# Map mix behind the first chunk's weighing, another order of the last two tiles' normalising, and a last chunk of its two real tiles

### What does this kernel compute?

```python
# layer 0 (in the kernel: pass 0, "weighted")
w = silu(edge_scalars @ fcW1) @ fcW2          # 192 weights for each edge
edge_feat = w * (f[edge_src] x edge_attr)     # by kinds: outA, outB, outC, outD
agg = segment_sum(edge_feat, edge_dst)
x = layernorm(x + cos(angle) * sc + sin(angle) * conv(agg))   # angle from agg @ W3
# layer 1 (pass 1): the same gather and sum without weights
m_agg = segment_sum(message(x[src], sh), dst)
x = layernorm(x + x + relu(m_agg mapped by W1..W5 and Ws, Wv))
```

### Which lines change?

1. `take_mix` on VectorE comes behind the weighing and the spread of chunk 0; TensorE's wait for it is moved out of `mix_maps` to the line after its call.
2. ScalarE closes a tile (`close_row`) once more in the tail of pass 0, before the loop over the tiles that are left, and that loop closes each tile itself, before the wait for the joined extra row.
3. The last chunk makes and uses the weights of one bank only (two tiles) and sums two tiles only, in both passes for the sum.

```diff
--- before.py
+++ after.py
@@ -46,6 +46,8 @@
 LAST_ROWS = EDGES - (REAL_TILES - 1) * P
 FRONT = (CH + 1) // 2
 SPAN = FRONT * P
+END_TILES = REAL_TILES - (NCH - 1) * CH
+assert END_TILES == 2
 
 G = 7
 ACT_ROWS = 3
@@ -488,6 +490,18 @@
         banks_of = [[0, 1], [4, 5], [6], [2, 3]]
         NB = len(banks_of)
 
+        def is_end(c):
+            return isinstance(c, int) and c == NCH - 1
+
+        def banks_in(c):
+            return 1 if is_end(c) else NB
+
+        def marks_in(c):
+            return banks_in(c) + 1 if is_end(c) else NB
+
+        def tiles_in(c):
+            return END_TILES if is_end(c) else CH
+
 
 
 
@@ -689,13 +703,15 @@
                 pe.wait_ge(hid_active, c + 1)
 
                 for banks, tiles in (((0, 1), (0, 4, 1, 5)), ((2, 3), (6, 2, 3))):
-                    if not (isinstance(c, int) and c == 0):
+                    if not (isinstance(c, int) and c == 0) and banks[0] < banks_in(c):
                         pe.wait_ge(w_used, (c - 1) * NB + (banks[1] + 1))
                     for k in tiles:
                         b = next(b for b in banks if k in banks_of[b])
                         j = banks_of[b].index(k)
                         part = slice(0, HID) if k < FRONT else slice(HID, 2 * HID)
                         at = k % FRONT * P
+                        if b >= banks_in(c):
+                            continue
                         mm = pe.matmul(w_banks[:, b, j * WNUM:(j + 1) * WNUM], hidden[part, at:at + P],
                                        keep["fc2"][part, :], start=True, stop=True)
                         if k == banks_of[b][-1]:
@@ -706,11 +722,11 @@
             pe.reg_mov(passes, 0)
             pe.reg_mov(extra, 0)
 
-            def sum_window(h, n, made, count):
+            def sum_window(h, n, made, count, tiles):
 
                 pe.wait_ge(window_added, n + 1)
                 pe.wait_ge(made, count)
-                rows = [(k, product[:, h % 2, k, :] if weighted else gathered[:, h, k, :]) for k in range(CH)]
+                rows = [(k, product[:, h % 2, k, :] if weighted else gathered[:, h, k, :]) for k in range(tiles)]
                 for k, row in rows:
                     mm = pe.matmul(window[:, 0:width], spread[:, h % 2, k, :], row,
                                    start=(k == 0), stop=row is rows[-1][1])
@@ -723,13 +739,13 @@
                     if takes_parts(c, p):
                         pe.wait_ge(fetch_copied, copies_until(j, p))
                 if weighted:
-                    sum_window(h, pe.snap(passes), w_used, (c + 1) * NB)
+                    sum_window(h, pe.snap(passes), w_used, c * NB + marks_in(c), tiles_in(c))
                 else:
-                    sum_window(h, pe.snap(passes), spread_ready, c + 1)
+                    sum_window(h, pe.snap(passes), spread_ready, c + 1, tiles_in(c))
                 lo, hi = bounds(pe, c)
                 with pe.If(hi - lo >= WIN):
                     with pe.Fori(lo + WIN, hi + 1, WIN):
-                        sum_window(h, pe.snap(passes), more_spread, pe.snap(extra) + 1)
+                        sum_window(h, pe.snap(passes), more_spread, pe.snap(extra) + 1, tiles_in(c))
                         pe.reg_add(extra, extra, 1)
 
             def join_rows(place):
@@ -786,7 +802,6 @@
                         at = (k * 3 + c) * MUL1
                         mm = pe.matmul(map_bank[:, at:at + MUL1], mid_v[:, c, cols], end_v[:], start=True, stop=True)
                 mm.then_inc(mixed, 1)
-                pe.wait_ge(mix_taken, 1)
 
             begun, done = node_counter(pe, "pe_begun"), node_counter(pe, "pe_done")
             pe.sem_inc(transposed, 1)
@@ -800,6 +815,7 @@
                 make_weights(0)
                 make_hidden(1, 0, 1)
                 mix_maps()
+                pe.wait_ge(mix_taken, 1)
 
             def step(c, i, h, j, p):
                 if weighted and not is_last(c, 1):
@@ -994,9 +1010,9 @@
                     if_begun(act, begun, stored, close_row)
             if_ready(act, LOOPS - 1, begun, turn_out)
             if_begun(act, begun, done, take_results)
-            over_rest(act, begun, turn_out, take_results)
+            if_begun(act, begun, stored, close_row)
+            over_rest(act, begun, turn_out, take_results, close_row)
             act.wait_ge(transposed, NT + 2)
-            over_rest(act, stored, close_row)
             take_rows(slice(NT, NT + 1))
             norm_row(NT)
             store_row(NT)
@@ -1023,7 +1039,7 @@
 
                 slot, half = h % RING, h % 2
                 dve.wait_ge(rows_in[slot], rows_landed(c, i, h))
-                for b, tiles in enumerate(banks_of):
+                for b, tiles in enumerate(banks_of[:banks_in(c)]):
                     m, pair = len(tiles), slice(tiles[0], tiles[-1] + 1)
                     dve.wait_ge(w_ready, c * NB + b + 1)
                     w = w_banks[:, b, 0:m * WNUM].rearrange("p (t w) -> p t w", t=m)
@@ -1039,7 +1055,7 @@
                                 [P, 2, 3, MUL1]),
                             gathered[:, slot, k, MUL0:D].rearrange("p (c u) -> p c u", c=3).unsqueeze(1).broadcast_to(
                                 [P, 2, 3, MUL1]), ALU.mult)
-                    if b < NB - 1:
+                    if b < banks_in(c) - 1 or is_end(c):
                         last.then_inc(w_used, 1)
 
             def make_spread(c, h, first, place, numbers):
@@ -1105,9 +1121,10 @@
                 dve.wait_ge(keep["y_in"], 32)
             dve.sem_inc(window_added, 1)
             if weighted:
-                take_mix()
                 weigh(0, 0, 0)
             first_spread(0, 0)
+            if weighted:
+                take_mix()
 
             def normalise_node(tile):
                 row = keep["rows"][:, bass.ds(tile, 1), :].rearrange("p t f -> p (t f)")
```

### Where does the old version spend its time?

The page is one execution under the profiler, slowest core; times in us unless marked ns, Lnnn a source line. Parts: engine busy times, 40 slices in busy tenths (PEclk is TensorE's granted clock), DMA queues, the critical chain, the costliest instruction groups (busy, mean ns, idle before and its releaser), DMA issues. The chain is left out here.

```text
span 3871.3 us, 78677 instructions
## 1 busy us (share of the span) xinstructions
PE 3448.6 (89%) x18807; PEld 2763.7 (71%) x18808; DVE 2827.7 (73%) x5554; ACT 603.2 (16%) x1944; POOL 2831.9 (73%) x3002
## 2 busy tenths in 40 slices
PE   5999899998999998998995998999998999989887
PEld 4656555555555555655665888888888888889887
DVE  3766666666666666666676888888888888888876
ACT  1122122121221221221222000000000000000000
POOL 3777777777777777777765777777777777777775
PEclk7999899999898989988897999999999999999998
DMA  8555444344434443444332343443333334343333
GB/s 262 151 143 149 140 111 105 106 111 106 109 106 106 111 111 99 111 111 107 103 98 62 100 101 96 101 101 96 101 97 100 101 97 104 97 100 101 97 96 90
DMA packets 335277, 425.27 MB, mean 110 GB/s; under 512 B 69153, under 2 KB 255041, under 8 KB 334737
## 3 DMA queue, kind: packets, MB, share of 16 engines
q0 software_dynamic: 144080, 247.64, 26.8%
q1 hardware_dynamic: 163312, 135.71, 11.6%
q10 hardware_dynamic: 27600, 38.33, 2.9%
HBM read 336.37 MB, written 85.03 MB: 109 GB/s over the span
## 5 line engine op out<-in xcount | busy, mean ns | idle before, releaser
L599 POOL DMA_INDIRECT gathered<-src_table,edge_src x1563 | 1478.1, 946 | 511.8 <-issue 473.7
L599 POOL DMA_INDIRECT gathered<-x_table,edge_src x1426 | 1348.7, 946 | 484.6 <-issue 429.6
L715 PE MATMUL window<-product,spread 128*128 128x320 f32 x3150 | 1021.7, 482 | 4.4 <-DVE spread L1052 3.3
L715 PEld LDWEIGHTS window<-product,spread 128*128 128x128 f32 x3150 | 645.8, 211 | 458.5 <-issue 248.8
L715 PE MATMUL window<-gathered,spread 128*128 128x160 f32 x3150 | 491.3, 309 | 113.5 <-DMA gathered<-x_table,edge_src 89.1
L1030 DVE TENSOR_TENSOR product<-w_banks,gathered 128x256 f32<-128x256 f32 (+1 forms) x896 | 342.7, 382 | 338.8 <-DMA gathered<-src_table,edge_src 320.6
L775 PE MATMUL fetch_bank_even<-row_parts,match 128*128 128x320 f32 x3381 | 539.0, 316 | 15.3 <-DVE match L1180 14.0
L715 PEld LDWEIGHTS window<-gathered,spread 128*128 128x128 f32 x3150 | 454.9, 196 | 136.2 <-issue 111.1
L775 PE MATMUL fetch_bank_odd<-row_parts,match 128*128 128x320 f32 x3332 | 527.8, 315 | 18.9 <-DVE match L1180 18.9
L699 PE MATMUL w_banks<-fc,hidden 64*128 64x192 f32 x3136 | 393.2, 353 | 160.3 <-DVE spread L1052 138.7
L775 PEld LDWEIGHTS fetch_bank_even<-row_parts,match 128*128 128x128 f32 x3381 | 505.5, 191 | 22.2 <-DVE match L1180 20.7
(11 more groups left out here) (139 smaller groups left out, 1872.6 us busy)
## 6 DMA issues: line engine op xcount, KB each, us to landing
slab<-total SPq DMA_DIRECT2D x452, 80.0 KB
total<-slab SPq DMA_DIRECT2D x450, 80.0 KB
sums<-total SPq DMA_DIRECT2D x98, 320.0 KB
gathered<-src_table,edge_src POOLq DMA_INDIRECT x1563
gathered<-x_table,edge_src POOLq DMA_INDIRECT x1426
total<-zeros ACTq DMA_DIRECT2D x55, 320.0 KB
total<-zeros SPq DMA_DIRECT2D x45, 320.0 KB
radial<-in_radial ACTq DMA_DIRECT2D x224, 32.0 KB
```

The costliest lines, as they stand in the source:

```text
L599: pool.indirect_dma_start(gathered[0:rows, h, k, :], None, table, bass.IndirectOffsetOnAxis(keep["src"][0:rows, t:t + 1], axis=0),).then_i ...
L715: mm = pe.matmul(window[:, 0:width], spread[:, h % 2, k, :], row, start=(k == 0), stop=row is rows[-1][1])
```

### What were the times without the change?

| what | value |
|---|---|
| median of 3 runs (lowest, highest) | 3883.1 us (3882.37, 3885.73) |
| the profiled execution: its time, its span | 3873.38 us, 3871.3 us |
| PE / PEld busy | 3448.6 us (89%) / 2763.7 us (71%) |
| DVE busy | 2827.7 us (73%) |
| ACT busy | 603.2 us (16%) |
| POOL busy | 2831.9 us (73%) |
| mean granted TensorE clock | 0.934 of full speed |
| the chain that ended last, by line | POOL gathered L599 23%, issue 9%, DVE match L1180 3%, PE fetch_bank_even L775 2% |

### What was expected?

GpSimd's row gathers were taken to set the first pass's pace, and the last add's slab load to hold the second's end. Gains 5.2 + 6.1 + 1.0 = 12.3 us, from 3883.1 to 3870.8 us, range 3866.0 to 3875.5.

### Faster or slower?

The edit hardly moved the run time (-0.3%).

The kernel takes 3871.4 us (median of 8 runs, 3865.5 to 3875.6) against 3883.1 us for eight runs of before (3880.7 to 3885.7): a ratio of 0.997, 95% interval 0.9961 to 0.9979, so 8 to 15 us faster. A difference between the two traces is therefore read stretch by stretch and not as a whole.

A forecast was written before the change was run, and what follows sets the result against it.

The forecast's parts named there:

- the end of the first pass: Close of the first pass: earlier tile closes let ScalarE take the extra row at about 2050.5 instead of 2056.7, 6.1 us.
- the start of the first pass: Start of the first pass: chunk 0 weighed and spread while the mix is awaited, 5.2 of GpSimd's 8.4 us wait regained.
- The third term: Last chunk: smaller weights and weighing bring the first pass's next-to-last window about 1 us forward; second pass 0 us.
- The way to the other side: Earlier gathers meet clearing and weight transfers, clock stays low longer: gains drown, 3884 us; within 0.2% 0.07, slower 0.02.

### Why was the prediction right in its sum, and where its terms were off?

Forecast were 12.3 us, to 3870.8 us; measured were 11.6, to 3871.4 us, with an interval of 8 to 15 us. That the sum came so near is in part luck: each of its three terms was too large by the parts timed alone, which add up to 9.8 us.

The main cause of the outcome is the end of the first pass. Before, ScalarE closed (scaled and stored) the last two tiles of 128 rows only after TensorE's join of the one extra row that is left over, in series with VectorE's scale factors for the last of them, and took the extra row 23.6 us after the last load of sums was issued; after the change it takes it 17.4 us after. The prediction said 6.1 us, from the extra row's time (2056.7 us) to the end of its join (about 2050.5, which makes 6.2 by these rounded times); the trace has 6.2 for the whole stretch up to the second pass's first gather (31.39 to 25.24 us). With the order of the closes changed alone the kernel took 3871.1 us against 3876.5, 5.4 us less (1.6 to 8.5). This step was right in mechanism, and in size as far as the runs can tell.

The second cause is the start of the first pass. Before, VectorE took the map mix (small matrices that TensorE multiplies for the second pass) ahead of weighing chunk 0, and GpSimd waited 8.4 us for that chunk's spread (the matrices with which TensorE sums a chunk); the change turns the two about. The prediction said that this wait would not come home whole, as TensorE makes chunk 1's weights behind the mix and sums chunk 0 (window 0) before chunk 2's weights. So it was: two waits of 1.1 and 3.2 us took its place, and 4.6 us came home in the trace, 3.8 us (3876.5 to 3872.7) with the mix moved alone. The term said 5.2 and was 0.6 to 1.4 us too large. It lay in how far the chain behind the mix moves forward: chunk 2's weighing began 54.1 us behind the first gather before and 50.6 after, 3.5 us, where the bounds were 3 to 6 and the sum took a value near their upper end. GpSimd moved further than the chain, 4.4 us by its first gather of chunk 6 (60.7 us behind the first gather before, 56.3 after): before, the slot of the ring that it needs had been free for 1.2 us when GpSimd came to it, and after the change GpSimd stood waiting for it. Window 0 was no help: 6.4 us before, 6.9 after. The prediction had chunk 0 weighed from about 63 us; it was weighed from 70.0, when its `edge_y` had been loaded, which cost nothing, as the gather that needs its slot came at 89.3. With the mix left out altogether, its loads too, both waits vanished and the kernel took 3862.9 us, 13.6 less than before, so TensorE's place behind the mix still holds the start after the change. Most of that is not multiplying: in the trace after, TensorE waited 12.5 us for the mix's inputs to be loaded and then worked 10.2 us. Whether loading them earlier, or putting the mix behind chunk 1's weights, would free the start was not tried.

The third term is the one that was mis-sized in proportion: the last chunk's smaller work was given 1.0 us in the first pass. The last sums load went out 0.4 us earlier in its stretch (19.93 to 19.57 us), and with the last chunk's cut alone the kernel took 3875.9 us against 3876.5, within what the runs can tell. The add of the next-to-last window, which the prediction saw 1 us earlier, came 11.06 us behind the last gather before and 11.04 after. What was overlooked is the pipeline around it: that add also depends on when TensorE reaches the window ahead. With the old last chunk this ranged, in three executions, from 0.75 us ahead of the last gather to 0.61 behind it, and was level in the trace of before; with the new one it was 0.64 to 0.79 behind in all three. At nearly the same arrival (0.6 and 0.7 us behind) the add came at 11.7 us with the old chunk and at 10.9 with the new, so the smaller work is worth 0.8 us there, and the late arrival took it back. At the issue of the last sums load, three executions with the new chunk are 0.5 us ahead of three with the old on average. Why TensorE arrived late in all three is open. For the second pass the prediction gave the term nothing, as the last add waits for its slab (the rows of totals that it is added to); it waited 4.3 us before and 5.05 after, with the sum of two tiles ready in 0.71 us: the matmuls saved became a longer wait for the slab.

That slab is loaded behind the store before it: issued 2.33 us after that store (3842.86 and 3845.19 us), and added to 2.70 us later; behind the last store (3848.24 us) the load of sums goes out 2.03 us later. The Trainium skill bears on this ("DMA: Bandwidth & Descriptors", "Anatomy of one DMA — SWDGE (gpsimd) path"): a DMA has a fixed cost of about 2.0 us, most of it the wait for the receipt of the last byte. Its figure is for transfers issued from GpSimd; with the 436 GB/s that the page adds for the data, an estimate for the 80 KB of a slab is 2.2 us, and the two stores issued here from SyncE, at 2.33 and 2.03 us, are near it. Matmuls left out do not shorten that: with 4 instead of 14 of them the add waited longer.

The way to the other side, early gathers colliding with the clearing and weight transfers and a clock that stays low for longer, did not come about: gathers ran at 946 ns each before and after, the mix began 26.0 us behind the first gather after the change and 26.9 before, and the last tile's map matmuls took 3.05 us in both. Only window 0 was 0.6 us longer.

The three parts alone sum to 9.8 us (0.25%), the whole measured 11.6 us (0.30%) at another time, when the kernel before took 6.6 us longer. With 8 to 15 us for the whole and about 3.5 us either way on each part, whether the parts help each other is not shown.

### What carries over to other kernels?

Where one engine issues without a gap through a whole stage, look for its few long waits and for what lies after its last instruction: here a wait of 8.4 us and a tail of 31 us gave back 9.1 us in 3876 by the runs timed apart, and 30 matmuls less gave 0.6 us, which those runs cannot tell from nothing. When a wait is taken off a queue that runs ahead by a few buffers, follow the chain behind it for as many buffers: little more comes home than the producer two or three buffers on has moved (4.4 us here, where it moved 3.5). Look too at what that producer itself waits for: here it was a load, for longer than the work behind it took. And work that is put behind a late producer (a row behind a join) should be asked what else stands in that order without needing it, as the two closes did.

### What did the runs show of the hardware that was not expected?

TensorE's clock in the first stretches of pass 0, before the change: busy times in each stretch, with the granted clock (PEclk) as a share of full speed.

```profile
core 0: us, PE busy (x) PEld busy (x) DVE busy (x) ACT busy (x) POOL busy (x), PEclk, DMA share, GB/s
79.00:89.20 10.20, 10.19 (x40) 9.21 (x40) 0.00 (x0) 0.00 (x0) 6.07 (x7) 0.50 0.62 223
89.20:96.00 6.80, 2.57 (x13) 2.07 (x14) 6.62 (x19) 0.00 (x0) 0.70 (x1) 0.50 0.00 0
96.70:103.00 6.30, 6.30 (x11) 3.31 (x11) 2.91 (x8) 0.60 (x1) 4.78 (x6) 0.50 0.45 125
104.00:112.00 8.00, 8.00 (x40) 5.06 (x40) 5.54 (x16) 0.60 (x1) 6.12 (x7) 1.00 0.49 130
```

From 79.0 to 89.2 us TensorE was busy 10.19 of 10.20 us with the mix's 40 matmuls, and the granted clock stayed at 0.50, which is 1.2 GHz. After a stretch of 6.8 us in which TensorE was busy for 2.57, it was still there until 103 us, through the first 4.3 of window 0's 6.37 us, and stood at 1.00 (2.4 GHz) from 104 us. An engine busy from end to end is thus no sign of the high clock, and a stretch's matmuls have to be priced at the clock that its own row shows. The Trainium skill ("TensorE: Matmul & The Clock Gate", "Part 1: The HAM clock gate (the "warmup" mystery)") names the same two levels, and the trace agrees on them.

The ten map matmuls of the last tile ran in 3.05 us in five of the six executions, and in 1.64 us where the closes alone were moved, by the same code: over the stretches around them the granted clock was 0.52 after the change and 0.72 there, and in the tail this alone makes 1.4 us of difference between executions.

The kernel before had a median of 3883.1 us when it was timed beside the change and 3876.5 us beside the four experiments, 0.17% apart, more than either of the two parts that worked; whether it was another chip is not known. Only runs beside each other could tell the parts.
